# A three-layer hybrid network on eight cores: the order of the semaphore waits in front of an instruction

## The edit

Where an instruction has several waits, their order is changed, so that the wait which is usually signalled last comes first. At some places a wait is left out because another one implies it: `squares_ready` for the banks of the queries and keys (`rotated` implies it), in `factor` the wait for the squares where `c_p_ready` implies it, and in `square` the waits for `c_p_ready`, and for `c_u_ready` from the third square on. In the transposes of the probabilities and of the queries and keys the wait for the data moves from behind the waits for the bank to their front. Steps, their order, their data and their signals are the same.

```diff
--- before.py
+++ after.py
@@ -336,7 +336,6 @@
         self.after("c_z0", itself, "turn")
 
     def layers_12(self):
-        self.after("squares_ready", itself, "queries_keys")
         self.after("rotated", itself, "queries_keys")
         self.after("f_hidden_ready", itself, "up_value")
         self.after("b_mix_ready", itself, "mix")
@@ -474,8 +473,8 @@
                                 ALU.add).then_inc(sem["rot_summed"], 1)
 
     def scale_qk(g):
+        pool_wait("rot_summed", at(g))
         pool_wait("rnorm_ready", 2 * at(g))
-        pool_wait("rot_summed", at(g))
         nc.gpsimd.tensor_tensor(f.rot_c[:, g % 2], f.rot_c[:, g % 2],
                                 f.rnorm[:, g % 4, :].unsqueeze(2).to_broadcast([P, 16, D]),
                                 ALU.mult).then_inc(sem["qk_normed"], 1)
@@ -565,9 +564,9 @@
         invert_sums(g, 1)
 
     def sum_squares(g):
+        dve_wait("squares_ready", at(g))
         if g >= 4:
             dve_wait("rnorm_ready", 2 * at(g - 4) - 1)
-        dve_wait("squares_ready", at(g))
         nc.vector.tensor_reduce(f.ss[:, g % 4, :], f.sq[:, g % 2, :].rearrange("p (h d) -> p h d", d=D), AX.X,
                                 ALU.add).then_inc(sem["ss_summed"], 1)
 
@@ -648,8 +647,8 @@
     def gate(q):
         layer, _, width = s.groups[q]
         n = width * P
+        dve_wait("f_up_done", group_at(q))
         dve_wait("f_gelu_ready", group_at(q))
-        dve_wait("f_up_done", group_at(q))
         if q >= 2:
             dve_wait("f_down_done", group_at(q - 2))
         for c, (_, m) in enumerate(CH):
@@ -786,17 +785,18 @@
     at, group_at = s.at, s.group_at
 
     def transpose_probs(g, half):
-        wait(f"probs_ready_{half}", at(g))
         for h in range(half * H // 2, (half + 1) * H // 2):
             last = nc.tensor.transpose(mem.bank45[:, h * P:(h + 1) * P], f.probs[:, g % 4, h, :],
                                        mem.ident[:, :])
         last.then_inc(sem[f"pT_done_{half}"], 1)
 
     def transpose_probs_0(g):
+        wait("probs_ready_0", at(g))
         banks.bank4()
         transpose_probs(g, 0)
 
     def transpose_probs_1(g):
+        wait("probs_ready_1", at(g))
         banks.bank5()
         transpose_probs(g, 1)
 
@@ -834,8 +834,8 @@
         last.then_inc(sem["f_shifted"], 1)
 
     def values_by_probs(g):
+        wait("pT_ready_1", at(g))
         wait("pT_ready_0", at(g))
-        wait("pT_ready_1", at(g))
         wait("v_ready", at(g))
         wait(f"v0_ready_{g % 4}", s.v0_copies(g))
         banks.bank3()
@@ -850,7 +850,6 @@
         last.then_inc(sem["pv_done"], 1)
 
     def transpose_pairs(g, a, done):
-        wait("qk_normed", at(g))
         for c in range(4):
             last = nc.tensor.transpose(mem.bank45[:, (4 * a + c) * P:(4 * a + c + 1) * P],
                                        f.rot_c[:, g % 2, 8 * a + 2 * c:8 * a + 2 * c + 2, :],
@@ -858,10 +857,12 @@
         last.then_inc(sem[done], 1)
 
     def transpose_q(g):
+        wait("qk_normed", at(g))
         banks.bank4()
         transpose_pairs(g, 0, "qT_done")
 
     def transpose_k(g):
+        wait("qk_normed", at(g))
         banks.bank5()
         transpose_pairs(g, 1, "kT_done")
 
@@ -889,8 +890,8 @@
 
     def sims(g):
         i, n = s.place(g), f.zero_key
+        wait("kT_ready", at(g))
         wait("qT_ready", at(g))
-        wait("kT_ready", at(g))
         wait(*key_zeroed)
         banks.bank67()
         for c in range(4):
@@ -2251,11 +2252,12 @@
         def factor(n):
             def add(i):
 
-                wait(f"c_sq_done_{i % 2}", FACTORS * (i // 2) + n + 1)
                 if n < POWERS:
                     wait(f"c_p_ready_{i % 2}", POWERS * (i // 2) + n + 1)
-                elif i >= 2:
-                    wait("c_z_done", at(i - 2))
+                else:
+                    wait(f"c_sq_done_{i % 2}", FACTORS * (i // 2) + n + 1)
+                    if i >= 2:
+                        wait("c_z_done", at(i - 2))
                 wait(f"c_u_ready_{i % 2}", FACTORS * (i // 2) + n)
                 u = a.pu[:, i % 2, (n + 1) % 2, :, 1] if n < POWERS else a.u[:, i % 2]
                 nc.vector.tensor_tensor(u, a.pu[:, i % 2, n % 2, :, 1], powers_bank(i)[:, :, 1], ALU.add) \
@@ -2323,8 +2325,8 @@
 
         def y_finished(i):
             n = out_at(i)
+            dve.wait_ge(sem["d_rstd"], 2 * n)
             dve.wait_ge(sem["d_c1"], n)
-            dve.wait_ge(sem["d_rstd"], 2 * n)
             dve.wait_ge(sem["d_bonus"], 4 * n - 1)
             for e in range(HB):
                 last = nc.vector.scalar_tensor_tensor(
@@ -2380,8 +2382,8 @@
 
     def tensor(pe, wait, banks):
         def chunk_parts(i):
+            wait("c_hat", 2 * at(i))
             wait("c_z_ready", at(i))
-            wait("c_hat", 2 * at(i))
             banks.layers_6()
             for e in range(HB):
                 last = nc.tensor.matmul(mem.bank67[head(e), 0:PARTS], a.z[:, e, 0, :], a.hat[:, :, 1, head(e)],
@@ -2465,9 +2467,9 @@
 
         def square(n, i):
             if n:
-                wait(f"c_u_ready_{i % 2}", FACTORS * (i // 2) + n)
-                wait(f"c_p_ready_{i % 2}", POWERS * (i // 2) + n)
                 wait(f"c_p_turned_{i % 2}", POWERS * (i // 2) + n)
+                if n == 1:
+                    wait(f"c_u_ready_{i % 2}", FACTORS * (i // 2) + n)
             else:
                 wait("c_acc", at(i))
                 if i >= 2:
@@ -2550,8 +2552,8 @@
 
         def state(c, i):
             n = NC * i + c
+            wait("c_own_ready", at(i))
             wait("c_m_ready", at(i))
-            wait("c_own_ready", at(i))
             wait("b_cleared", 4)
             banks.layers_4()
             if n >= 1:
```

## The computation

```python
# local attention of the transformer block (8 heads of 64, windows of 64), twice
h = shift_token(x); q, k, v = jnp.split(h @ wqkv, 3, axis=-1)      # to heads
q, k = l2norm(q) * qs, l2norm(k) * ksc
q, k = rotary_xpos(q, k)
sim = jnp.einsum('bhwid,bhwjd->bhwij', bq, bk)                     # own and previous window
attn = jax.nn.softmax(jnp.where(mask, -big, sim), axis=-1)
x = x + jnp.einsum('bhwij,bhwjd->bhwid', attn, bv) @ wo
h = layernorm(shift_token(x)) @ w1 + b1
a, g = jnp.split(h, 2, axis=-1)
x = x + (a * gelu(g)) @ w2 + b2
# the recurrence of the time mixing
def step(S, inp):
    rt, dt, kt, vt, at, bt = inp
    sa = jnp.einsum('bhij,bhj->bhi', S, at)
    S = S * dt[:, :, None, :] + sa[..., None] * bt[:, :, None, :] + vt[..., None] * kt[:, :, None, :]
    return S, jnp.einsum('bhij,bhj->bhi', S, rt)
```

## Baseline

| | before |
|---|---|
| times of 3 executions, us | 538.87, 559.52, 570.9 (median 559.52) |
| the profiled execution: its time, us | 538.49 |
| span of its slowest core (all cores), us | 536.7 (528.4 to 536.7) |
| granted TensorE clock, eight cores | 0.943 to 0.955 |
| TensorE / weight loads busy, us | 440.6 / 316.4 |
| VectorE / ScalarE / GpSimd busy, us | 393.8 / 311.4 / 302.1 |
| instructions | 14493 |

### Profiler output for the unedited kernel

One profiled execution on the slowest core, in us unless ns is written; L12 is line 12 of the kernel. 1 busy time (PEld: TensorE's weight loads), 2 busy tenths in 40 slices (PEclk: granted clock), 3 DMA queues, 4 the chain that ended last, 5 costly groups with the idle time before them and its releaser, 6 DMA issues.

```text
span 536.7 us, 14493 instructions; the slowest of 8 cores (528.4 to 536.7 us)
## 1 busy us (share of the span) xinstructions
PE 440.6 (82%) x5626; PEld 316.4 (59%) x5626; DVE 393.8 (73%) x1089; ACT 311.4 (58%) x920; POOL 302.1 (56%) x415
## 2 busy tenths in 40 slices
PE   0936477999897888989799668888997999877996
PEld 0636135668674666778455346666654577545785
DVE  3344579987769888647848887987778984669845
ACT  0330039878756887772239855674442986357961
POOL 2513478875457659634244978552477783158831
PEclk9967699999999999999999975999898999989999
DMA  7930001010001000200000000000000210000000
GB/s 226 298 116 1 0 21 41 21 41 23 10 1 40 22 21 21 50 3 1 2 0 2 1 2 3 4 4 5 3 2 1 61 25 9 20 20 22 21 11 26
DMA packets 11124, 16.12 MB, mean 30 GB/s; under 512 B 2352, under 2 KB 6320, under 8 KB 10928
## 3 DMA queue, kind: packets, MB, share of 16 engines
q1 hardware_dynamic: 11056, 15.20, 10.5%
HBM read 8.57 MB, written 0.33 MB: 17 GB/s over the span
## 4 chain that ended last, share of the span: by engine, by line
PE 52%; DVE 20%; ACT 10%; issue 5%; POOL 1%; DVEq 0%; ACTq 0%; POOLq 0%
PE bank L809 7%; PE bank L919 6%; PE bank L846 5%; PE bank L886 4%; PE bank L791 4%; DVE rot_c L589 3%; PE bank L819 3%; PE bank L901 2%; ACT probs L756 2%; PE bank L879 2%; PE bank L2485 2%; ACT L90 2%; DVE logits L541 2%; DVE rot_s L590 2%; PE bank L855 2%
## 5 line engine op out<-in xcount | busy, mean ns | idle before, releaser
L756 ACT ACTIVATE probs<-logits,neg_max 128x128 f32<-128x128 f32 x208 | 81.0, 395 | 12.0 <-DVE neg_max L546 11.9
L456 POOL TENSOR_TENSOR probs<-probs,sums 128x512 f32<-128x512 f32 x52 | 53.7, 1040 | 32.9 <-DVE sums L558 32.7
L473 POOL TENSOR_TENSOR rot_c<-rot_c,rot_s 128x1024 f32<-128x1024 f32 x26 | 61.3, 2358 | 7.9 <-DVE rot_s L591 7.9
L809 PE MATMUL bank<-wqkv,hT 128*128 128x512 f32 x104 | 57.6, 681 | 8.6 <-DVE rot_s L591 4.2
L479 POOL TENSOR_TENSOR rot_c<-rot_c,rnorm 128x1024 f32<-128x1024 f32 x26 | 49.4, 1901 | 12.1 <-ACT rnorm L735 10.9
L706 ACT ACTIVATE sq<-bank 128x1024 f32<-128x1024 f32 x26 | 26.5, 1020 | 44.8 <-PE bank L809 44.6
L919 PE MATMUL bank<-hnT,w 128*128 128x256 f32 (+1 forms) x168 | 39.2, 371 | 3.9 <-DVE rot_s L591 3.1
L756 ACT ACTIVATION_READ_ACCUMULATOR probs<-logits,neg_max 128x1 f32 x208 | 40.0, 192 | 0.0
L541 DVE TENSOR_TENSOR logits<-bank,mask 128x512 f32<-128x512 f32 x52 | 35.3, 679 | 4.0 <-PE bank L901 3.8
L546 DVE TENSOR_REDUCE neg_max<-logits 128x4 f32<-128x512 f32 x52 | 35.7, 686 | 1.8
L791 PE MATMUL bank<-ident,probs 128*128 128x128 f32 x208 | 31.7, 279 | 6.4 <-POOL probs L456 3.0
(11 more groups left out here) (297 smaller groups left out, 1133.1 us busy)
## 6 DMA issues: line engine op xcount, KB each, us to landing
v<-v SPq DMA_DIRECT2D x48, 128.0 KB, 2.3
wqkv<-in_wqkv_dram SPq DMA_DIRECT2D x1, 1536.0 KB, 13.4
rope_raw<-in_rope_dram SPq DMA_DIRECT2D x1, 1024.0 KB, 8.4
w<-in_w_dram SPq DMA_DIRECT2D x1, 682.0 KB, 13.9
a_x<-in_x_own_dram SPq DMA_DIRECT2D x2, 256.0 KB, 4.7
x_res<-in_x_ring_dram SPq DMA_DIRECT2D x1, 512.0 KB, 9.7
wo<-in_wo_dram SPq DMA_DIRECT2D x1, 512.0 KB, 15.2
a_weights<-in_a_w_dram SPq DMA_DIRECT2D x1, 448.0 KB, 4.8
```

Source lines behind the costliest of these rows:

```text
L456: nc.gpsimd.tensor_tensor(f.probs[:, g % 4, heads], f.probs[:, g % 4, heads], f.sums[:, g % 4, 1, heads].unsqueeze(2).to_broadcast([P, H / ...
L473: nc.gpsimd.tensor_tensor(f.rot_c[:, g % 2], f.rot_c[:, g % 2], f.rot_s[:, g % 2], ALU.add).then_inc(sem["rot_summed"], 1)
L756: last = nc.scalar.activation(f.probs[:, g % 4, h, :], f.logits[:, g % 2, h, :], ACT.Exp, bias=f.neg_max[:, g % 4, h:h + 1], accum_out=f.s ...
L809: last = nc.tensor.matmul(mem.bank12[:, a * 512:(a + 1) * 512], f.hT[:, c0:c0 + P], mem.wqkv[:, s.layer(g), a * 512:(a + 1) * 512], start= ...
```

## A guess before measuring

TensorE was busy 440.6 of 536.7 us and on 52% of the chain that ended last. 3 us with open sign and some 1 us saved were summed as -1 us (-5 to +4); from 538.49 us, 537.5 us, range 532 to 561.

## Measured

New time over old: 0.996, so close to no change.

| | before | after |
|---|---|---|
| time, median of 22 executions each, us | 539.28 | 537.35 |
| ratio, 95% interval | | 0.996 (0.9943 to 0.9977) |
| profiled execution: span of its slowest core, us | 536.7 | 534.1 |
| cores of that execution, us | 528.4 to 536.7 | 524.1 to 534.1 |
| instructions | 14493 | 14454 |

The ratio leaves out four executions of either kernel (559.5 to 572.1 us before; 537.5, 542.0, 586.4 and 586.5 us after), in which one die ran longer than the other at a lower granted clock or the time lay far above the fastest. The change makes the kernel faster by 0.4%, some 2 us.

The account below looks back on a forecast made before the run.

Parts of the forecast that it names:

- Small, and on the path only where an engine is blocked: All engines' queues: the change acts only where an instruction stood idle for a signal; within 2% had chance 0.93.
- The price of one place: Weight load of the transposes: 0.10 us from copy's end to start, of which one wait in the queue is 0.03 us.
- The number of places: Reordered sites and squaring stage: 300 places, perhaps one in three really waiting and on the path, so 100 x 0.03 us.
- The reorder, "sign open": Reordered waits: 3 us either way, paying if the first wait stays with the instruction, costing if the others are left behind it.
- The waits left out, "some 1 us": Implied waits dropped from the engines' queues: they pay whichever way the order works, some 1 us.
- The strongest way to the other side: Blocked starts on the path: two further waits handled behind the last signal, 150 x 0.06 = 9 us, a time of 547.5 us.

## Looking back

### Why the forecast time came out, and the parts of the prediction did not

**The main cause.** The change is 0.4% faster (539.28 to 537.35 us, ratio 0.996, 0.9943 to 0.9977) because some instructions are released sooner after the last signal they wait for. The program carries one wait on the instruction itself and puts the others into wait instructions in front of it. Where the last signal meets a wait instruction, a free engine starts 104 ns after it (weight load) or 92 ns (VectorE); where it meets the instruction's own wait, after 42 or 23 ns. Per core, the change took 18 weight loads and 17 VectorE instructions, net, from the first form to the second. At 62 and 69 ns each that is 2.3 us if all lie on the path. The mean core span at equal clock, that is, read off a line through span and clock of all cores at one clock for both kernels, fell by 2.6 to 2.7 us with one slope for all kernels, and by 2.2 to 2.9 us with the slopes of single kernels. That the place of a wait counts, and hardly its number, is shown by 588 waits on long reached counts that were added to TensorE's steps: where the program has them ahead of the blocking wait (the one whose signal is still missing) the time was 0.9963 of the kernel before, and where it has them behind 1.0211. And with the last signalled wait moved to the front in the squaring stage alone, no wait left out, the kernel took 0.9965 of the time before.

**Small, and on the path only where an engine is blocked: right.** The prediction said that the change acts only between the last signal and a start, forecast 537.5 us and gave 0.93 to no change beyond 2%. The measured median is 537.35 us. That it came so near is in part luck: the prediction took 1 us from the 538.49 us of one execution, and the kernel before has a median of 539.28 us, of which the change took 1.9 us.

**The price of one place: too small by half, and from a misread row.** The prediction took 0.10 us from a copy to the weight load of the transposes, and 0.03 us of it as the part of one wait in the queue. That load did not wait for that copy; its last signal was the product on GpSimd, met by a wait instruction, and by chance also 104 ns before the start. With the last signal on the weight load itself it is 42 ns, so the part is 62 ns.

**The number of places: too large by three.** It put 100 late starts on the path. The change moves 35 of them per core. The two errors nearly cancel: 100 x 0.03 = 3 us against 35 x 0.065 = 2.3 us. The prediction left the sign of its 3 us open, though, and did not count them in its sum.

**The reorder, "sign open": nothing that the time can show.** With the implied waits put back, the new order alone measured 0.9997 (0.9969 to 1.0026), and 0.5 to 0.6 us less at equal clock. Place is not worthless, but the wait put first was often not the last to be signalled. On VectorE the order turned 10 starts, worth 0.7 us. TensorE kept its 71 late starts behind a wait instruction: the chunk states won four, and the similarities went from 8 to 12, at little cost, since three of them started 60 ns after the signal. In GpSimd's scaling some 9 starts a core waited long for the sum before, and as many wait long for the norm now.

**The waits left out, "some 1 us": most of the gain, for another reason.** Alone they measured 0.9946 (0.9925 to 0.9968), and 1.8 of the 2.6 to 2.7 us at equal clock. The prediction had the saving as work that a queue no longer does. What counted is that fewer waits in front let the last signalled one stand on the instruction: in the squares the turned power's wait moved from the wait instruction onto the weight load, and of 10 late starts a core behind a wait instruction 1 is left. The sum of -1 us for the whole change was short by about half.

**The strongest way to the other side: the wrong half of an "if".** It let the waits written after the last signalled one be handled after it, for 9 us more. The built program does the opposite: the first wait written stays on the instruction and the rest goes ahead. The mechanism itself is real: the two kernels with 588 added waits on long reached counts, ahead of the blocking wait and behind it, lie 13 us apart in their mean times.

**Not foreseen: the clock.** Before, the granted TensorE clock averages 0.947 to 0.948 over the cores, after 0.951; at 3.6 us for 0.01 that is 1.2 to 1.6 us of the 3.8 to 4.3 us by which the mean core span fell. The kernel with 588 waits behind the blocking one had 0.940. Shorter idle stretches went together with a higher clock, but no run set the clock apart from the waits, so this share is read off a line through all cores and was not shown by an experiment. The metric, the slowest core, gains 2 us and not 4.

**Open.** Leaving waits out and reordering them in the squaring stage alone measured 0.9944 and 0.9965 with overlapping intervals; a saving by number beyond the one by place is at most a fraction of a microsecond at equal clock and was not resolved. Both ratios also show more than the 1 us that their late starts account for, which goes with the clock as far as the line through the cores tells.

### What to carry to other kernels

Read from the built program which of an instruction's waits it carries and which became wait instructions ahead of it, and then from the trace which semaphore really fires last; a guess by role ("the probabilities come after the bank") was wrong about as often as right: in the transposes of the probabilities 7 late starts a core stood behind a wait instruction before, and 8 after. Move the last one onto the instruction, and leave out what others imply chiefly where that lets it move; the gain here was 60 to 70 ns for each start that is released late, so count those starts first. Never put conditions that are long met behind one that blocks.

### What the hardware showed that was not expected

- A wait instruction that blocks adds 62 (weight load), 69 (VectorE) and 64 ns (GpSimd) to the release of the next instruction, much the same on three engines whose own release takes 42, 23 and 69 ns.
- If the last signal meets the second of two conditions in one wait instruction, it adds less: 17 ns for weight loads (59 against 42) and 56 ns on VectorE (79 against 23).
- Met wait instructions (on counts reached long ago) behind the blocking one delay the start further: weight loads started 104, 215, 271 and 422 ns after the signal (medians) with one to four wait instructions from the blocking one on.
- The same wait instructions ahead of the blocking one cost some 3 ns each in the span (588 of them, 1.8 us at equal clock).
- Cores that run the same program in one execution differ in their clock (0.935 to 0.964 after the change) and in their span by 10 us, which is four to five times the effect studied here.
